# Second feed-forward stage rewritten in transposed form, its row statistics moved into the steps of the second attention

## The edit

The call of `ffn1` and its block are gone; the stage's buffers, loads and operations are appended to the engine lists of the second attention, so that no barrier lies between them. Row statistics of each batch are taken in an attention step, one step after the batch's result was added to x. The weights are prepared in attention step 0, and the first two groups are normalised in the last steps. The two normalisations become one (variance scaled and two small constants folded), so there is one set of transposes, and the logits are taken from the normalised rows. The argmax is found with a maximum, an equality and a rank in place of the eight-wide maximum and its index. The mask is bfloat16 and four-fold (one part for the spread, three for b2 split into three bfloat16 parts). The down-product holds W2 stationary and streams 512 tokens; its result is transposed back on TensorE before it is added to x. The loops are unrolled, and the work is staggered over groups: a step handles the transposes of t, logits, up and spread of t-1, and down and back of t-2.

The core of the diff; buffers, loads, stores and the preparation on GpSimd, ScalarE and TensorE are left out, and so is the old `ffn1`, which is removed whole.

```diff
             self.renew_semaphores()
             self.attention(1)
-            self.ffn1()
...
+                    if l == 1:
+                        first_statistics, first_norm = self.ffn1_norms(dve, s["x_add"])
                     for t in range(FIRST, B + 4):
                         for j in range(GB):
...
                                 rotate_swapped(w, g)
                         if 0 <= t - 4 < B:
                             add_x(t - 4)
+                        if l == 1 and 0 <= t - 5 < B:
+                            first_statistics(t - 5)
                         if 0 <= t < B:
...
                             maxima(t, 2)
                             maxima(t, 3)
+                        if l == 1 and t == 0:
+                            self.ffn1_weights_dve(dve, TAIL_BANK)
+                        if l == 1 and t >= B:
+                            if t - B >= 1 and t - B < 3:
+                                first_norm(t - B - 1)
                         if t in (-12, -8):
                             head_columns(t // 4 + 4)
-
+                    if l == 1:
+                        first_statistics(B - 1)
+                        self.ffn1_dve(dve, s["x_add"], A_BANK, P2_BANK, TAIL_BANK)
...
+                        if l == 1 and t == 0:
+                            self.ffn1_weights_pe(pe, TAIL_BANK)
...
                             transpose_y(t - 3)
+                    if l == 1:
+                        self.ffn1_pe(pe, s, B_BANK, A_BANK, P1_BANK, P2_BANK, PV_BANK, TAIL_BANK)
...
+    def ffn1_weights_dve(self, dve, bank):
+        nc, ps, f = self.nc, self.psum, self.f1
+        dve.wait_ge(f.s["w_in"], 16 * 8)
+        nc.vector.tensor_copy(f.b2_parts[:, 0], f.b2[:]).then_inc(f.s["b2_hi"], 1)
+        for e in range(E1):
+            last = nc.vector.tensor_scalar(f.w1s[:, e], f.w1[:, e], f.lns[:, e:e + 1], None, ALU.mult)
+        last.then_inc(f.s["w_folded"], 1)
+        dve.wait_ge(f.s["b2_hi"], 1)
+        nc.vector.tensor_tensor(f.b2_rest[:], f.b2[:], f.b2_parts[:, 0], ALU.subtract).then_inc(f.s["b2_rest"], 1)
+        dve.wait_ge(f.s["fold_mm"], 1)
+        nc.vector.tensor_tensor(f.b1e[:], ps[:, bank, 0:NB1], f.b1[:], ALU.add).then_inc(f.s["bias"], 1)
+        dve.wait_ge(f.s["b2_rest"], 1)
+        nc.vector.tensor_copy(f.b2_parts[:, 1], f.b2_rest[:]).then_inc(f.s["b2_mid"], 1)
+        dve.wait_ge(f.s["b2_mid"], 1)
+        nc.vector.tensor_tensor(f.b2_parts[:, 2], f.b2_rest[:], f.b2_parts[:, 1], ALU.subtract).then_inc(f.s["b2_low"], 1)
+
...
+    def ffn1_pool(self, pool):
+        nc, f = self.nc, self.f1
+        for g in range(G):
+            pool.wait_ge(f.s["mv"], GB * (g + 1))
+            nc.gpsimd.tensor_scalar(f.veps[:, g % 2], f.mv[:, g, :, 1], 1.0 + EPS_LN, EPS_LN * EPS_LN,
+                                    ALU.mult, ALU.add).then_inc(f.s["veps"], 1)
+            pool.wait_ge(f.s["veps"], g + 1)
+            wait(pool, f.s["xh"], g - 1)
+            nc.gpsimd.tensor_tensor(f.rstd[:, g % 2], f.veps[:, g % 2], self.half[:, 0:GB], ALU.pow,
+                                    ).then_inc(f.s["rstd"], 1)
+
+    def ffn1_act(self, act, XT_BANK, GATE_BANK, UP_BANK, DOWN_BANK):
+        nc, ps, f = self.nc, self.psum, self.f1
+
+        def copy_xT(g):
+            act.wait_ge(f.s["xh_tr"], g + 1)
+            wait(act, f.s["up"], NB1 * (g - 1))
+            nc.scalar.activation(f.xT[:, g % 2], ps[:, XT_BANK], ACT.Copy).then_inc(f.s["xT"], 1)
+
+        def copy_out(g):
+            act.wait_ge(f.s["down"], g + 1)
+            wait(act, f.s["back"], g)
+            nc.scalar.activation(f.outT[:], ps[:, DOWN_BANK], ACT.Copy).then_inc(f.s["outT"], 1)
+
+        def copy_mask(g):
+            act.wait_ge(f.s["mask_tr"], g + 1)
+            wait(act, f.s["down"], g)
+            nc.scalar.activation(f.maskT[:], ps[0:4 * E1, GATE_BANK].bitcast(BF16)[:, GT:2 * GT], ACT.Copy,
+                                 ).then_inc(f.s["maskT"], 1)
+
+        def gelu(g):
+            act.wait_ge(f.s["bias"], 1)
+            wait(act, f.s["hm"], NB1 * (g - 1))
+            for blk in range(NB1):
+                act.wait_ge(f.s["up"], NB1 * g + blk + 1)
+                nc.scalar.activation(f.hg[:, g % 2, blk], ps[:, UP_BANK + blk], ACT.Gelu, bias=f.b1e[:, blk:blk + 1],
+                                     ).then_inc(f.s["gelu"], 1)
+
+        copy_xT(0)
+        for t in range(1, G + 2):
+            if t < G:
+                copy_xT(t)
+            if t >= 2:
+                copy_out(t - 2)
+            if t - 1 < G:
+                copy_mask(t - 1)
+                gelu(t - 1)
+
+    def ffn1_norms(self, dve, x_add):
+        nc, f = self.nc, self.f1
+
+        def statistics(b):
+            dve.wait_ge(x_add, b + 1)
+            nc.vector.bn_stats(f.bn[:, b // GB % 2, b % GB], self.x[:, b]).then_inc(f.s["stats"], 1)
+            dve.wait_ge(f.s["stats"], b + 1)
+            nc.vector.bn_aggr(f.mv[:, b // GB, b % GB], f.bn[:, b // GB % 2, b % GB]).then_inc(f.s["mv"], 1)
+
+        def norm(g):
+            dve.wait_ge(f.s["mv"], GB * (g + 1))
+            dve.wait_ge(f.s["rstd"], g + 1)
+            wait(dve, f.s["xh_tr"], g - 1)
+            for j in range(GB):
+                last = nc.vector.tensor_scalar(f.xh[:, g % 2, bass.ts(j, P)], self.x[:, GB * g + j],
+                                               f.mv[:, g, j, 0:1], f.rstd[:, g % 2, j:j + 1], ALU.subtract, ALU.mult)
+            last.then_inc(f.s["xh"], 1)
+
+        return statistics, norm
+
+    def ffn1_dve(self, dve, x_add, GATE_BANK, SPREAD_BANK, BACK_BANK):
+        nc, ps, f = self.nc, self.psum, self.f1
+        statistics, norm = self.ffn1_norms(dve, x_add)
+        dve.wait_ge(f.s["ranked"], 1)
+        logit = ps[:, GATE_BANK, 0:GB * E1].rearrange("p (j e) -> p j e", j=GB)
+
+        def route(g):
+
+            dve.wait_ge(f.s["logit_mm"], g + 1)
+            nc.vector.tensor_reduce(f.top[:], logit, AX, ALU.max).then_inc(f.s["top"], 1)
+            dve.wait_ge(f.s["top"], g + 1)
+            nc.vector.tensor_tensor(f.eq[:], logit, f.top[:].unsqueeze(2).to_broadcast([P, GB, E1]), ALU.is_equal,
+                                    ).then_inc(f.s["eq"], 1)
+            dve.wait_ge(f.s["eq"], g + 1)
+            nc.vector.tensor_tensor(f.eq[:], f.eq[:], f.rank[:].unsqueeze(1).to_broadcast([P, GB, E1]), ALU.mult,
+                                    ).then_inc(f.s["rank"], 1)
+            dve.wait_ge(f.s["rank"], g + 1)
+            nc.vector.tensor_reduce(f.best[:], f.eq[:], AX, ALU.max).then_inc(f.s["best"], 1)
+            dve.wait_ge(f.s["best"], g + 1)
+            wait(dve, f.s["mask_tr"], g)
+            nc.vector.tensor_tensor(f.mask[:], f.rank[:].unsqueeze(1).unsqueeze(1).to_broadcast([P, GB, 4, E1]),
+                                    f.best[:].unsqueeze(2).unsqueeze(2).to_broadcast([P, GB, 4, E1]), ALU.is_equal,
+                                    ).then_inc(f.s["mask"], 1)
+
+        def gated(g):
+            dve.wait_ge(f.s["spread"], g + 1)
+            dve.wait_ge(f.s["gelu"], NB1 * (g + 1))
+            wait(dve, f.s["down"], g)
+            for blk in range(NB1):
+                nc.vector.tensor_tensor(f.hm[:, blk], f.hg[:, g % 2, blk], ps[:, SPREAD_BANK + blk], ALU.mult,
+                                        ).then_inc(f.s["hm"], 1)
+
+        def add_x(g):
+            dve.wait_ge(f.s["back"], g + 1)
+            nc.vector.tensor_tensor(self.x[:, bass.ts(g, GB)], ps[:, BACK_BANK].rearrange("p (j n) -> p j n", j=GB),
+                                    self.x[:, bass.ts(g, GB)], ALU.add).then_inc(f.s["out"], 1)
+
+        for t in range(1, G + 2):
+            if t >= 2:
+                gated(t - 2)
+            if t - 1 < G:
+                route(t - 1)
+            if t + 1 < G:
+                norm(t + 1)
+            if t >= 2:
+                add_x(t - 2)
+
+    def ffn1_pe(self, pe, a, XT_BANK, GATE_BANK, UP_BANK, SPREAD_BANK, DOWN_BANK, BACK_BANK):
+
+        nc, ps, f = self.nc, self.psum, self.f1
+
+        def transposes(g):
+            pe.wait_ge(f.s["xh"], g + 1)
+            if g == 0:
+                pe.wait_ge(a["xT"], G)
+                pe.wait_ge(a["v_out"], G)
+            wait(pe, f.s["xT"], g)
+            self.transpose_in(pe, XT_BANK, f.xh[:, g % 2]).then_inc(f.s["xh_tr"], 1)
+
+        def logits(g):
+            pe.wait_ge(f.s["xT"], g + 1)
+            if g == 0:
+                pe.wait_ge(a["rest_q"], G)
+                pe.wait_ge(a["rest_k"], G)
+            wait(pe, f.s["maskT"], g)
+            for j in range(GB):
+                last = nc.tensor.matmul(ps[:, GATE_BANK, j * E1:(j + 1) * E1], f.xT[:, g % 2, bass.ts(j, P)], f.wg[:],
+                                        start=True, stop=True)
+            last.then_inc(f.s["logit_mm"], 1)
+
+        def up(g):
+            if g == 0:
+                pe.wait_ge(f.s["w_folded"], 1)
+                pe.wait_ge(a["negmax"], 4 * B)
+            for blk in range(NB1):
```

(145 more changed lines are left out.)

237 lines of the change are left out of this document (removed).

## What the kernel has to compute

```python
def _L1_ffn_ref(x, Wg, ln_scale, ln_bias, W1, b1, W2, b2):
    xt = x.reshape(Bs * Ts, Ds)
    logits = xt @ Wg.T
    top1 = jnp.argmax(logits, axis=-1)
    mu = jnp.mean(xt, axis=-1, keepdims=True)
    var = jnp.mean(jnp.square(xt - mu), axis=-1, keepdims=True)
    xhat = (xt - mu) * jax.lax.rsqrt(var + LN_EPS)
    def body(y, p):
        s_e, b_e, w1, bb1, w2, bb2, eid = p
        h = jax.nn.gelu((xhat * s_e + b_e) @ w1 + bb1, approximate=False)
        out = h @ w2 + bb2
        mask = (top1 == eid)[:, None].astype(out.dtype)
        return (y + mask * out, None)
    ...
x = x + _L0_xattn_ref(_layernorm(x), ctx_1024, ctx_1024, ...)
x = x + _L0_ffn_ref(_layernorm(x), ...)
x = x + _L1_xattn_ref(_layernorm(x), ctx_1024, ...)
x = x + _L1_ffn_ref(_layernorm(x), ...)
```

## Baseline

| what | value |
| --- | --- |
| time, median of 3 runs | 916.85 us (915.63 to 923.55) |
| profiled execution, its own time | 920.03 us |
| profiled execution, span | 918.3 us |
| busy TensorE / VectorE / ScalarE / GpSimd | 733.3 / 569.9 / 509.4 / 326.8 us |
| mean granted TensorE clock | 0.879 |
| last operation of the second attention ends, second feed-forward starts | about 811 us |

### Its profile

The page is one execution under the profiler, slowest core; times in us unless marked ns, Lnnn a source line. Parts: engine busy times, 40 slices in busy tenths (PEclk is TensorE's granted clock), DMA queues, the critical chain, the costliest instruction groups (busy, mean ns, idle before and its releaser), DMA issues. The chain is left out here.

```text
span 918.3 us, 19745 instructions
## 1 busy us (share of the span) xinstructions
PE 733.3 (80%) x6678; PEld 547.7 (60%) x6678; DVE 569.9 (62%) x1521; ACT 509.4 (55%) x811; POOL 326.8 (36%) x507
## 2 busy tenths in 40 slices
PE   5779999995788132799999995464888899957997
PEld 4546766663766021688888885342665566635664
DVE  6788887773885111455555555647788877545882
ACT  4358888883477102555555564124677788822331
POOL 5565444313727773000000003675665421112220
PEclk9899999998579655899999997776899999975997
DMA  4596655511004120211211202377356554000000
GB/s 149 88 143 121 121 107 96 106 43 48 24 8 140 51 75 26 69 47 48 68 49 47 69 26 78 81 112 123 70 98 97 81 83 51 2 14 0 35 24 35
DMA packets 69248, 63.27 MB, mean 69 GB/s; under 512 B 7938, under 2 KB 60452, under 8 KB 69156
## 3 DMA queue, kind: packets, MB, share of 16 engines
q1 hardware_dynamic: 55716, 48.93, 27.1%
q0 software_dynamic: 4096, 8.40, 3.5%
q10 hardware_dynamic: 9344, 4.72, 1.8%
HBM read 21.16 MB, written 15.66 MB: 40 GB/s over the span
## 5 line engine op out<-in xcount | busy, mean ns | idle before, releaser
L559 DVE TENSOR_REDUCE a_negmax<-psum 128x4 f32<-128x512 f32 x256 | 164.3, 685 | 5.0 <-PE psum L663 3.2
L432 ACT ACTIVATE temp<-psum 128x1024 f32<-128x1024 f32 x128 | 131.1, 1024 | 22.3 <-PE psum L674 14.2
L1216 DVE TENSOR_TENSOR f_h_lo<-psum,f_h_hi 128x512 fp32r<-128x512 f32 x71 | 49.1, 692 | 83.1 <-ACT f_h_hi L1024 83.1
L663 PE MATMUL psum<-a_k_stack,a_q_stack 96*128 96x256 bf16 x512 | 82.1, 278 | 13.9 <-DVE a_negmax L559 13.3
L688 PE MATMUL psum<-temp,a_v_st 128*18 128x128 f32 x2048 | 81.4, 276 | 5.3 <-ACT a_q_stack L447 1.2
L674 PE MATMUL psum<-a_q_stack,a_k_stack 128*128 128x128 bf16 x1024 | 79.9, 222 | 4.3 <-ACT temp L432 3.0
L674 PEld LDWEIGHTS psum<-a_q_stack,a_k_stack 128*128 128x128 bf16 x1024 | 61.5, 99 | 27.0 <-issue 26.8
L937 POOL DMA_INDIRECT xs<-scratch,slots x64 | 64.6, 1009 | 35.1 <-issue 35.1
L317 POOL MEMSET a_nm_cols<- 128x256 bf16 x2 | 0.6, 312 | 209.0 <-POOLq L105 209.0
L688 PEld LDWEIGHTS psum<-temp,a_v_st 128*18 128x18 f32 x2048 | 46.5, 97 | 46.6 <-issue 39.4
L370 POOL CAST a_nm_cols<-a_negmax 128x16 bf16<-128x16 f32 x64 | 13.7, 213 | 170.1 <-DVE a_negmax L559 169.7
(11 more groups left out here) (220 smaller groups left out, 1801.3 us busy)
## 6 DMA issues: line engine op xcount, KB each, us to landing
a_k_stack<-a_k_parts SPq DMA_DIRECT2D x192, 64.0 KB
a_q_stack<-a_q_parts SPq DMA_DIRECT2D x96, 128.0 KB
xs<-zeros ACTq DMA_DIRECT2D x8, 576.0 KB, 4.7
f_w_in<-in_f_w SPq DMA_DIRECT2D x18, 256.0 KB
scratch<-xs SPq DMA_DIRECT2D x18, 256.0 KB, 3.1
ys<-scratch SPq DMA_DIRECT2D x17, 256.0 KB, 2.4
scratch<-in_ctx SPq DMA_DIRECT2D x16, 256.0 KB
x<-in_x SPq DMA_DIRECT2D x8, 256.0 KB, 6.4
```

The source lines that it names most:

```text
L432: nc.scalar.activation(pt[:, unit].rearrange("p a b t -> p (a b t)"), ps[:, P2_BANK:P2_BANK + 2].rearrange("p a n -> p (a n)"), ACT.Exp, s ...
L559: nc.vector.tensor_reduce(negmax[:, b % 2, :, 2 * unit:2 * unit + 2].rearrange("p n b -> p b n"), ps[:, P1_BANK + unit % 2].rearrange("p ( ...
L663: last = nc.tensor.matmul(ps[:, P1_BANK + unit % 2, 2 * j * P:2 * (j + 1) * P], q_cols(b, blk, STACK_ROWS), k_cols(b, blk, STACK_ROWS, sli ...
L1216: nc.vector.tensor_tensor(h_lo[:, n % 2], ps[:, H_BANKS[n % 2]], h_hi[:, n % 2], ALU.subtract,).then_inc(s["bh_lo"], 1)
```

## Measured

The edit saved 3.3% of the run time.

The changed kernel takes 887.85 us (median of 10 runs, 883.44 to 890.09); the kernel before, run beside it, took 921.1 us (median of 10). The ratio is 0.967, with a 95% interval of 0.963 to 0.971: faster by about 3.3%. The profiled execution took 885.16 us, with a span of 883.4 us.

What follows compares the result with a forecast made beforehand. The prediction took TensorE to bound the new stage, at 73 us in place of 107: 917 - 34 + 9 for statistics in the attention, less 3 for barrier and loose ends, gives 889 us, 8 times in 10 between 875 and 903.

Steps and rivals of the forecast that it cites:

- TensorE sets the pace of the new stage: In the new stage TensorE stays the limit at 7.5 us per group with gaps; VectorE and ScalarE finish behind it.
- The start of the stage: New stage from 811 us: first step 8 us, plus 4 for a stretch at lower clock, within 73 in place of 107.
- the old lead-in: First 22 us of the old stage, from about 811 us: TensorE busy for 9, granted clock 0.59.
- The cost in the attention: Second attention: statistics add about 0.5 us per batch, charged nearly whole in 18 crowded steps, a third later: 9 us.
- The 3 us for the barrier: Between attention and new stage: 3 us gained for the barrier and loose ends.
- The sum: Whole kernel: 917 - 34 + 9, less 3 for the barrier and loose ends, gives 889 us.
- The way to be slower: New stage: clock stays lower throughout, about 14.6 us per group, kernel about 945 us; slower by over 1% given 0.03.

## Review

### Why the prediction was right, and which of its terms were off

The time fell inside the forecast range: 889 us was predicted, 887.85 measured. The main cause is the rewritten stage itself, with less work per group on TensorE and one normalisation in place of two. It is not the overlap with the attention. With the new stage put behind a barrier, and its statistics, loads and weight preparation taken out of the attention, the kernel still took 889.2 us. With the second normalisation put back into that kernel it took 910.0 us, and the time from the attention's last addition to x to the end went from 73.7 to 99.1 us. With the old down-product alone put back into the changed kernel it took 927.7 us, all of the gain gone, though some 20 us of that is a lower clock. No run put back the staggered order or the old routing alone.

**TensorE sets the pace of the new stage: right, its step over-estimated.** Forecast 7.5 us per group, measured 6.82, with TensorE busy in all 27 us of a 27 us window. The step that failed is the sum of durations: the eight groups of matmuls of a step last 7.56 us when added, but each begins before the modelled end of the one ahead. The old step was 9.3 us at full clock. Taken apart by runs at full clock: W2 with the tokens stationary costs 0.87 us more per group (7.69), b2 as an f32 product another 1.01 (8.70), and the remaining 0.6 no run took apart; by the rows it would be the second set of transposes (1.04 us for both sets before, 0.66 for one after) and the transposes of the f32 mask (0.60 against 0.40). The step's saving of 2.5 us over eight groups is about half of the 42.5 us that the stage gave. The Trainium skill's page "FP8 and Floating Point Precision" (TensorE Precision Notes) says that a true FP32 product takes four passes through the array. The trace goes that way without reaching four, with 1.98 us for two f32 products of 512 columns and 0.60 for two in bfloat16, 3.3 times as long.

**The start of the stage: somewhat too cautious.** Forecast were 8 us for a first step with 4 more for a low clock, then 52 for seven steps and 9 for the end. Counted from the attention's last addition to x and split at the spreads of the mask over the rows, it took 9.8, 47.5 and 8.0, so more than half of the error lies in the steps. From the last addition to that of the first output took 37.1 us before and 16.8 after, 20.3 less. Of these, 13.4 us lie ahead of the first spread, with the two normalisations in series as the main cause: with the second put back behind the barrier this part grew by 9.7 us (the whole start from 22.1 to 35.8), 8.0 of them the chains of the first two groups, each group paying 4.0 us for statistics, inverse root and norm while TensorE had next to nothing to do. The kernel before shows the same ping-pong between VectorE and GpSimd for its second group (VectorE, timeline; waits in brackets):

```profile
827.46 1.12 DVE L1496 TENSOR_SCALAR scratch<-x,f_mv,f_rstd 128x128 f32<-128x128 f32 x4 [1.61 <-issue]
828.62 0.87 DVE L1483 BATCH_NORM_STATS2 f_bn<-scratch 128x6 f32<-128x128 f32 x4
829.58 0.38 DVE L1487 BATCH_NORM_AGGREGATE f_mv<-f_bn 128x2 f32<-128x6 f32 x4
831.54 1.11 DVE L1496 TENSOR_SCALAR scratch<-scratch,f_mv,f_rstd 128x128 f32<-128x128 f32 x4 [1.59 <-issue]
```

The other 6.9 us lie between the first spread and the first output (14.0 us before, 7.0 after). There the kernel before ran TensorE without a pause, but at the lower clock:

```profile
833.00:848.00 15.00, 15.00 (x45) 9.48 (x45) 7.15 (x41) 1.97 (x3) 2.52 (x4) 0.50 0.00 0
```

So about a third of what the start gave is a low clock that the old stage still had in its first full step, while the forecast counted it in the old lead-in of 22 us only. In the changed kernel the low clock was there as forecast (0.50 from 818 to 828 us). Filler matmuls, whose results nobody reads, kept it high there and brought the first product of hidden units and mask (VectorE) 2.1 us forward; 1.0 was left at the first output, as the clock fell later instead.

**The cost in the attention: near in total, by luck.** Forecast 9 us for the statistics, which were charged nearly whole (about 0.5 us a batch) in 18 crowded steps and by a third later; the attention grew by 8.0. With the statistics taken out it shrank by 5.7, so the charge for them was too high: 3.5 us in its first fourteen distances from addition to addition, 0.25 each, and 2.2 in the later seventeen, 0.13 each. The other 2.3 are not statistics but lie in its first four batches, and went when loads and weight preparation left the attention as well. The trace puts 1.2 of it (the first batch, 6.74 us in place of 5.50) on three small DMAs issued from ScalarE (2.55 us), behind which VectorE waited 1.78 us in place of 0.39. This term was not in the sum. Two kernels with the same attention differ by 1.6 us there (158.9 and 160.5), so these sizes hold to about that.

**The 3 us for the barrier: not borne out.** Forecast were 3 us gained by leaving out the barrier and its loose ends. Putting the barrier, loads and preparation back, on top of the statistics, made the stage 1.6 us shorter in the profiled executions (73.7 against 75.3), with the clock back sooner.

**The sum.** The stage gave 42.5 us where 34 were forecast, the attention took 8.0 where 9 were, and the 3 for the barrier did not show: 34.5 us net in the profiled pair (266.5 to 232.0) where 28 were forecast. That the time came out within 2 us all the same is luck: the kernel before, run beside the changed one, took 921.1 us and not the 916.85 that the sum began with.

**The way to be slower** was a clock that stays low through the new stage, 945 us. In the changed kernel the clock was at 1.00 from 828 us to the last group. The danger was real, though: with the old down-product put back it fell repeatedly, and that cost about 20 us beyond TensorE's longer work (102.8 us from the attention's last addition to the end against 65.2, of which 1.9 us more in each of eight steps explain 15).

**What the overlap is worth** is not clear of the noise: statistics in the attention cost it 5.7 us and spared the stage 10.0 in one pair of profiled executions, while against the kernel with the barrier the whole difference is 0.6 us. The ratios are 0.967 for the changed kernel, 0.967 with the statistics back in the stage and 0.973 with the barrier, with overlapping intervals, so a few us for the overlap are not excluded.

### To carry to other kernels

Where one engine is busy all through a step, sum the distances from start to start of its operations, not their durations, and look first for short f32 products that can become wide ones, or bfloat16 ones, as each saves its time once per group. Work moved into an earlier stage with little slack is paid there in part: the statistics kept VectorE busy for about 15 us and stretched the attention by 5.7. Shortening the serial chain (here one normalisation in place of two) gained without such a bill. Count small DMAs issued from a compute engine as work of that engine: here three held ScalarE's next operation back by 2.44 us in the middle of a pipeline.

### What the runs showed of the hardware

The granted clock fell although TensorE had hardly paused. With the old down-product put back, TensorE was busy for 1.73 of the 2 us from 842 to 844, at clock 1.00, and then for 10.00 of the next 10 at 0.52:

```profile
842.00:844.00 2.00, 1.73 (x15) 1.54 (x13) 1.86 (x7) 0.60 (x1) 0.00 (x0) 1.00 0.00 0
844.00:854.00 10.00, 10.00 (x29) 5.79 (x29) 1.82 (x6) 1.78 (x4) 1.20 (x2) 0.52 0.08 28
```

The Trainium skill's page "TensorE: Matmul & The Clock Gate" (Why this matters for your kernels) ties such drops in mid-kernel to idle gaps between bursts of matmuls. This stretch, whose longest pause was 0.27 us, does not agree. In the changed kernel, busy without a pause from 828 to 876 us, it did not fall. Nor did it fall in the steps of the kernel before, which have the same short down-products:

```profile
853.00:905.00 52.00, 49.59 (x279) 34.07 (x278) 39.78 (x214) 18.48 (x34) 11.33 (x18) 1.00 0.07 26
```

So these products alone do not bring the drops, and what does stays open. With b2 in bfloat16 the profiled execution had none in its steps until the last group, but the other three of that kernel had lower mean clocks (0.866 to 0.883 against 0.896). A busy TensorE did not bring the clock back at once either: in the kernel before it stayed at 0.50 from 833 to 848 us with TensorE busy for all 15 us, while in the changed kernel it was back at 828 us, as the first group's up-products ended.
